# Audio tower on one core: the fourth pair of down products, the second combination, the copy of v and the finish of the older tile change places in the middle steps

## The chip, the cores and the metric

The kernel runs on one core of a Trainium2 chip. The metric is the device time of one execution in microseconds (us); the median of several executions is compared. The engines are named as in the profile: PE (TensorE, matrix products), PEld (its weight loads), DVE (VectorE), ACT (ScalarE), POOL (GpSimd) and SP (SyncE, which here only issues DMAs). Each engine works through its own instructions in order, and semaphores hold an instruction back until another engine has signalled.

## What is computed

The input x is 32 x 256 x 64. Three stages follow each other for each batch of 128 frames (the 256 frames are pooled to 128), and all numbers are float32:

```python
h = _L0_tok_ref(x, L0_tok_blur_kernel)          # max pool, 3-tap blur, max pool by 2
h = h + _L0_attn_ref(_layernorm(h), Wq, bq, Wk, bk, Wv, bv)   # causal attention, 64 wide
h = h + _L0_ffn_ref(_layernorm(h), gamma, beta, Wr, br, W1, b1, W2, b2)
```

with the feed-forward part, a mixture of 8 experts of which each frame uses 2:

```python
logits = einsum('bsd,de->bse', xn, Wr) + br
top_vals, top_idx = top_k(logits, 2); w = softmax(top_vals)
for e in range(8):
    h = gelu(einsum('bsd,dh->bsh', xn, W1[e]) + b1[e])      # 64 -> 128
    y_e = einsum('bsh,hd->bsd', h, W2[e]) + b2[e]           # 128 -> 64
    y = y + y_e * w_full[..., e, None]
```

## The kernel before, in words

The 32 batches are cut into 8 tiles of 4 batches (`J = 4`, so a tile is 4 x 128 = 512 columns). Every expert is computed for every frame, and the weights make all but two of them zero. The work is a software pipeline written by hand: a middle step `step(k)`, for k = 4 to 7, works on five tiles at once: p = k (first normalisation, projections, scores), t = k-1 (softmax, attention, residual, second normalisation), r = k-2 (router and the 8 "up" products with their gelu), d = k-3 (the 4 "down" products, each for a pair of experts) and o = k-4 (the sum is turned back and added to the output). What comes ahead of step 4 and behind step 7 is written out by hand as well. Each engine has its own `step(k)`, and the order of the calls in it is the order in which that engine works.

The names that matter here:

- `up(r, e)` (PE, lines 932 and 933) computes expert e's hidden layer in two products, with the high and the low part of the weight, into one of two PSUM banks, `hidden[e % 2]`. It waits for `g_ready`: the gelu of expert e-2 has to have read the bank.
- `gelu(r, e)` (ACT, line 482) reads that bank and writes `g_sb[r % 2][e]`, for the tile's downs one step later.
- `down(d, q)` (PE, line 946) computes experts 2q and 2q+1, 64 output columns each, side by side in one bank, `expert[q % 2]`. The trace counts 4 matmuls for one down. From the third on it waits for `yw_ready`: `combine` two pairs earlier has read the bank.
- `combine(d, q)` (DVE, line 718) adds the bias and multiplies by the router's weights `w_bc`, which came by DMA. `add_first`, `add_third`, `add_last` (POOL, lines 376, 381, 388) sum the four; `close(o)` (PE, line 1052) turns the sum back; `finish(o)` (DVE, lines 724 and 726) adds it to the tile, and SP stores the tile (line 295).
- `residual(t)` (lines 639, 642) takes the attention's result behind `attend(t)` (PE, line 1013), `moments_2(t)` (lines 650 to 657) its mean and spread. From these POOL makes `rstd2`, and `scale_2(t)` (lines 661 to 668) the input of `turn_x2(t)` (PE, line 960).
- `rank(r)`, `choose(r)`, `weigh(r)` (lines 695, 702) make the router's weights; `turn_w(r)` (PE, line 1041) turns them, and for r = 2 to 5 waits also for `finish` of the same step, since both use the bank `turned`. `take_w(r)` (line 709) copies them out; SP writes them to DRAM (line 300), waits until they have landed, and issues four DMAs that read them back spread over the partitions (`w_bc`, line 304) for `combine` one step later.
- `project(p)` (PE, lines 975 and 977) makes u and v of tile p. `take_v(p)` copies v to `v_sb`: in the middle steps DVE does it (line 623), in the prologue ACT's function of the same name (line 466). `take_x1`, `take_probs`, `take_u` (lines 454, 460, 474) and `take_x2` (line 447) are ACT's other copies. ACT loads a function table (ACT_TABLE_LOAD) ahead of the exps and again ahead of the first gelu of a step.

Of the kernel before, what the change touches and what calls it, by code (L numbers as in the profile page):

```python
# [16 lines left out]
def audio_tower(nc, x, band, rows, attn, w1, w1_cols, w2, out, w_dram):  # L17
# [23 lines left out]
    with ExitStack() as ctx:  # L41
# [204 lines left out]
        def pair_bank(d, q):  # L246
            if d == LAST and q >= 2:
                return scores[:, q - 2]
            return expert[q % 2][:]
# [14 lines left out]
        def live(n):  # L264
            return 0 <= n < TILES
# [154 lines left out]
        def _(act):  # L420
# [16 lines left out]
            def exps(t):  # L437
                if t >= 1:
                    act.wait_ge(probs_turned, t)
                for n, j in enumerate(TURN):  # L440
                    act.wait_ge(least_ready, J * t + n + 1)
                    nc.scalar.activation(probs[:, j], masked[:, j], ACT.Exp, bias=least[t % 2][:, j:j + 1],  # L442
                                         scale=-1.0).then_inc(probs_ready, 1)

            def take_x2(r):
                act.wait_ge(x2_turned, r + 1)
                nc.scalar.activation(x2t[r % 2][:], turned[:], ACT.Copy).then_inc(x2t_ready, 1)

            def take_x1(p):
                act.wait_ge(x1_turned, p + 1)  # L450
                if p >= 1:
                    act.wait_ge(scores_done, p)

                nc.scalar.activation(x1t[:], scores[:, 1, 0:2 * T], ACT.Identity, bias=one[:]).then_inc(x1t_ready, 1)

            def take_probs(t):
                act.wait_ge(probs_turned, t + 1)
                if t >= 1:
                    act.wait_ge(attn_done, t)
                nc.scalar.activation(probs_t[:].rearrange("p j t -> p (j t)"), turned[:], ACT.Copy).then_inc(probs_t_ready, 1)  # L460
# [15 lines left out]
            def gelu(r, e):  # L476
                act.wait_ge(hidden_done, E * r + e + 1)
                if r == 0 and e == 0:
                    act.wait_ge(b1_ready, 1)
                if r >= 2:  # L480
                    act.wait_ge(expert_done, PAIRS * (r - 2) + e // 2 + 1)
                nc.scalar.activation(g_sb[r % 2][e][:], hidden[e % 2][:], ACT.Gelu, bias=b1_f[:, e:e + 1]).then_inc(g_ready, 1)  # L482

            def share_gap(r):
                act.wait_ge(gap_ready, r + 1)
                nc.scalar.activation(tanh_gap[:], gap[:], ACT.Tanh, scale=0.5).then_inc(tanh_ready, 1)

            def step(k):
                p, t, r = k, k - 1, k - 2
                take_x2(r)  # L490
                exps(t)
                take_x1(p)
                take_probs(t)
                gelu(r, 0)
                gelu(r, 1)
                share_gap(r)
                take_u(p)
                for e in range(2, 6):
                    gelu(r, e)
                gelu(r, 6)  # L500
                gelu(r, 7)
# [68 lines left out]
        def _(dve):  # L570
# [48 lines left out]
            def take_v(p):  # L619
                dve.wait_ge(v_done, p + 1)  # L620
                if p >= 2:
                    dve.wait_ge(attn_done, p - 1)
                V.tensor_copy(v_sb[p % 2][:, :, 0:C].rearrange("p (s i) c -> p i s c", s=2),
                              scores[:, 1, 2 * T:4 * T].rearrange("p (i s c) -> p i s c", i=2, s=2)).then_inc(v_ready, 1)
# [12 lines left out]
            def residual(t):  # L637
                dve.wait_ge(attn_done, t + 1)
                V.reciprocal(rsum[:], mixed[:].rearrange("p (j c) -> p j c", j=J)[:, :, C]).then_inc(rsum_ready, 1)
                dve.wait_ge(rsum_ready, t + 1)  # L640
                for j in range(J):
                    last = V.scalar_tensor_tensor(out=h2_all[:, J * t + j], in0=mixed[:, j * T:j * T + C],
                                                  scalar=rsum[:, j:j + 1], in1=h_all[:, J * t + j],
                                                  op0=ALU.mult, op1=ALU.add)
                last.then_inc(h2_ready, 1)

            def moments_2(t):
                dve.wait_ge(h2_ready, t + 1)
                for j in range(J):
                    last = V.bn_stats(stats2[:, j], h2_all[:, J * t + j])  # L650
                last.then_inc(stats2_ready, 1)
                dve.wait_ge(stats2_ready, t + 1)
                for j in range(J):
                    last = V.bn_aggr(mom2[:, j], stats2[:, j])
                last.then_inc(mom2_ready, 1)
                dve.wait_ge(mom2_ready, t + 1)
                V.tensor_scalar(ve2[:], mom2[:, :, 1], 1.0 + EPS, EPS * EPS, ALU.mult, ALU.add).then_inc(ve2_ready, 1)  # L657
# [53 lines left out]
            def combine(d, q):  # L711
                dve.wait_ge(expert_done, PAIRS * d + q + 1)
                dve.wait_ge(w_spread[d % 2][q // 2], 32 * (d // 2 + 1))
                if d >= 1:
                    dve.wait_ge(sum_step, 3 * (d - 1) + (1, 1, 2, 3)[q])
                if d == 0 and q == 0:
                    dve.wait_ge(w2_in, 16)
                V.scalar_tensor_tensor(out=yw[q][:], in0=pair_bank(d, q), scalar=b2_sb[:, q:q + 1],  # L718
                                       in1=w_bc[d % 2][:, q], op0=ALU.add, op1=ALU.mult).then_inc(yw_ready, 1)
# [14 lines left out]
            def step(k):  # L734
                p, t, r, d, o = k, k - 1, k - 2, k - 3, k - 4
                if live(p + 1):
                    moments_1(p + 1)
                rank(r)
                if live(p + 1):
                    variance_1(p + 1)  # L740
                choose(r)
                combine(d, 0)
                take_v(p)
                if live(o):
                    finish(o)
                residual(t)
                weigh(r)
                moments_2(t)
                combine(d, 1)
                take_w(r)  # L750
                scale_2(t)
                combine(d, 2)
                combine(d, 3)
                smallest(p)
# [124 lines left out]
        def _(pe):  # L879
# [44 lines left out]
            def up(r, e):  # L924
                if r == 0 and e % 4 == 0:
                    pe.wait_ge(ffn_w_ready, e // 4 + 1)
                pe.wait_ge(x2t_ready, r + 1)
                if E * r + e >= 2:
                    pe.wait_ge(g_ready, E * r + e - 1)
                elif e == 1:  # L930
                    pe.wait_ge(ffn_w_ready, 2)
                MM(hidden[e % 2][:], w1_hi[:, e], x2t[r % 2][:], start=True, stop=False)  # L932
                MM(hidden[e % 2][:], w1_lo[:, e], x2t[r % 2][:], start=False, stop=True).then_inc(hidden_done, 1)  # L933

            def down(d, q):
                pe.wait_ge(g_ready, E * d + 2 * q + 2)
                if d == 0 and q == 0:
                    pe.wait_ge(h_ready, 5)
                    pe.wait_ge(w2_in, 16)
                if d == LAST and q >= 2:  # L940
                    pe.wait_ge(least_ready, J * TILES)
                    pe.wait_ge(v_ready, TILES)
                elif PAIRS * d + q >= 2:
                    pe.wait_ge(yw_ready, PAIRS * d + q - 1)
                for half in range(2):
                    last = MM(pair_bank(d, q)[half * C:(half + 1) * C], w2_sb[:, 2 * q + half], g_sb[d % 2][2 * q + half][:],  # L946
                              start=True, stop=True)
                last.then_inc(expert_done, 1)
# [126 lines left out]
            def step(k):  # L1075
                p, t, r, d, o = k, k - 1, k - 2, k - 3, k - 4
                down(d, 0)
                down(d, 1)
                logits(r)
                up(r, 0)  # L1080
                turn_x1(p)
                up(r, 1)
                turn_probs(t)
                project(p)
                if live(o):
                    close(o)
                attend(t)
                down(d, 2)
                up(r, 2)
                up(r, 3)  # L1090
                score(p)
                turn_w(r)
                up(r, 4)
                up(r, 5)
                down(d, 3)
                up(r, 6)
                up(r, 7)
                turn_x2(t)
# [156 lines left out]
```

## Time and profile before

| | |
|---|---|
| median of 3 runs | 137.88 us (137.63 to 137.93) |
| profiled execution | 137.85 us, its span 136.1 us |
| PE | busy 128.6 us, 95% of the span |
| DVE | busy 105.9 us, 78% |
| ACT | busy 87.4 us, 64% |
| POOL | busy 57.4 us, 42% |
| middle steps 4 to 7 (52.43 to 103.78) | 12.85, 12.84, 12.83, 12.83 us |
| granted TensorE clock | 1.00, in every slice of the span 9 tenths or more |

The span is what the trace covers; 1.75 us of the execution lie around it. A step is counted from the first matmul of `down(d, 0)` to the next step's. A matmul's start time can be trusted more than its end, because matmuls are pipelined and their ends are modelled: so distances on PE are taken from start to start. Some rows stand for several instructions in a row ("x4").

### The profile page before, as it was taken

How to read it: one execution, taken by the hardware profiler on the slowest of the kernel's cores; microseconds unless marked ns; L12 is line 12 of the kernel's file. 1: busy time of each engine (PE TensorE's matmuls, PEld its weight loads, DVE VectorE, ACT ScalarE, POOL GpSimd, SP SyncE). 2: the span in 40 equal slices, each digit the busy share in tenths (PEclk: the TensorE clock that was granted, in tenths of full speed). 3: DMA queues.
4: the chain of work that ended last, by engine and by line, in shares of the span. 5: the costliest groups of instructions: out<-in, count | busy, mean ns of one | idle time of the engine just before them, and what ended most of it. 6: DMA issues, size and time to landing. Idle time of an engine off the chain costs nothing.

```text
span 136.1 us, 2552 instructions
## 1 busy us (share of the span) xinstructions
PE 128.6 (95%) x664; PEld 76.2 (56%) x664; DVE 105.9 (78%) x532; ACT 87.4 (64%) x160; POOL 57.4 (42%) x64
## 2 busy tenths in 40 slices
PE   6997999799989999999999999999999799979992
PEld 2384665566737444865595558546754655343462
DVE  3269888999995997698899979895987778674571
ACT  4012473678769548985998699779977894815300
POOL 3002752062600639704971584265028306442770
PEclk9999999999999999999999999999999999999999
DMA  3999600000007501920761092139004900956702
GB/s 66 329 222 393 254 5 0 5 0 0 0 5 200 113 9 29 242 77 5 175 143 39 18 244 51 41 86 223 9 7 120 211 21 7 216 136 163 184 5 77
DMA packets 9166, 14.05 MB, mean 103 GB/s; under 512 B 960, under 2 KB 3520, under 8 KB 9152
## 3 DMA queue, kind: packets, MB, share of 16 engines
q1 hardware_dynamic: 8432, 13.12, 36.3%
q10 hardware_dynamic: 720, 0.77, 2.6%
q8 instruction: 6, 0.10, 0.3%
q14 instruction: 8, 0.07, 0.2%
HBM read 12.70 MB, written 1.18 MB: 102 GB/s over the span
## 4 chain that ended last, share of the span: by engine, by line
PE 74%; DVE 14%; issue 5%; POOL 4%; ACT 1%; DVEq 0%; POOLq 0%
PE expert L946 21%; PE hidden L932 12%; PE hidden L933 9%; PE mixed L1013 4%; PE turned L884 4%; PE mixed L1027 2%; PE turned L999 2%; PE scores L987 2%; PE turned L960 2%; PE scores L975 2%; PE scores L977 2%; POOL rstd L338 1%; PE turned L1052 1%; PE expert L895 1%; PE scores L946 1%
## 5 line engine op out<-in xcount | busy, mean ns | idle before, releaser
L482 ACT ACTIVATE g_sb<-hidden,b_f 128x512 f32<-128x512 f32 x64 | 40.6, 684 | 18.2 <-PE hidden L933 18.1
L946 PE MATMUL expert<-g_sb,w_b 128*64 128x512 f32 x120 | 30.4, 610 | 0.5 <-DVE yw L718 0.5
L932 PE MATMUL hidden<-x2t,w_hi 128*128 128x512 f32 x64 | 29.0, 454 | 0.3 <-ACT g_sb L482 0.2
L933 PE MATMUL hidden<-x2t,w_lo 128*128 128x512 f32 x64 | 25.2, 394 | 0.0
L718 DVE SCALAR_TENSOR_TENSOR yw<-expert,w_b,w_bc 128x512 f32<-128x512 f32 x30 | 21.9, 747 | 4.0 <-PE expert L946 3.2
L932 PEld LDWEIGHTS hidden<-x2t,w_hi 128*128 128x128 f32 x64 | 12.1, 189 | 14.6 <-issue 13.4
L358 POOL TENSOR_TENSOR rstd<-ve,minus_half 128x4 f32<-128x4 f32 x8 | 8.1, 1009 | 28.7 <-DVE ve L657 28.7
L376 POOL TENSOR_TENSOR y<-yw 128x512 f32<-128x512 f32 x8 | 10.3, 1291 | 10.2 <-DVE split L668 8.3
L338 POOL TENSOR_TENSOR rstd<-ve,minus_half 128x4 f32<-128x4 f32 x8 | 9.1, 1136 | 9.8 <-DVE ve L617 9.8
L933 PEld LDWEIGHTS hidden<-x2t,w_lo 128*128 128x128 f32 x64 | 12.1, 190 | 0.8
L946 PEld LDWEIGHTS expert<-g_sb,w_b 128*64 128x64 f32 x120 | 6.8, 135 | 10.2 <-issue 7.0
L381 POOL TENSOR_TENSOR y<-y,yw 128x512 f32<-128x512 f32 x8 | 10.2, 1277 | 3.6 <-DVE yw L718 2.7
L344 POOL TENSOR_TENSOR centred<-h_all,mom 128x256 f32<-128x256 f32 x7 | 4.3, 616 | 17.4 <-DVE mom L610 17.4
L442 ACT ACTIVATE probs<-masked,least 128x128 f32<-128x128 f32 x32 | 10.2, 391 | 1.8 <-DVE least L633 1.7
L388 POOL TENSOR_TENSOR y_sum<-y,yw 128x512 f32<-128x512 f32 x7 | 8.9, 1272 | 3.7 <-DVE yw L718 2.9
L442 ACT ACT_TABLE_LOAD x6 | 7.7, 1283 | 1.9 <-DVE least L633 1.8
L1013 PE MATMUL mixed<-v_sb,probs_t 128*128 128x65 f32 x64 | 8.2, 271 | 0.7 <-ACT probs_t L460 0.7
L1013 PEld LDWEIGHTS mixed<-v_sb,probs_t 128*128 128x128 f32 x64 | 7.8, 192 | 1.5 <-ACT probs_t L460 1.5
L584 DVE TENSOR_TENSOR y_all<-x_sb 128x1024 f32<-128x1024 f32 (+1 forms) x5 | 5.5, 1096 | 3.9 <-DMA x_sb<-in_x 3.9
L482 ACT ACT_TABLE_LOAD x6 | 7.7, 1283 | 0.1
L633 DVE CUSTOM_DVE_ANT_0 masked<-scores,mask 128x128 f32<-128x128 f32 x32 | 7.3, 284 | 0.4 <-PE scores L987 0.3
L1027 PEld LDWEIGHTS mixed<-wr_hl,x2t 128*128 128x128 f32 x32 | 4.2, 190 | 5.3 <-issue 4.5
(145 smaller groups left out, 226.5 us busy)
## 6 DMA issues: line engine op xcount, KB each, us to landing
w_bc<-w_dram SPq DMA_DIRECT2D x30, 256.0 KB, 4.6
x_sb<-in_x SPq DMA_DIRECT2D x3, 768.0 KB, 7.6
out<-h_all SPq DMA_DIRECT2D x7, 128.0 KB, 1.9
x_sb<-in_x SPq DMA_DIRECT2D x2, 384.0 KB, 5.0
w_bc<-w_dram ACTq DMA_DIRECT2D x2, 256.0 KB, 5.5
w_cols_sb<-in_w_cols SPq DMA_DIRECT2D x1, 260.0 KB, 9.9
w_b<-in_w SPq DMA_DIRECT2D x1, 258.0 KB, 9.5
w_sb<-in_w SPq DMA_DIRECT2D x1, 256.0 KB, 6.1
```

What stands on the lines that cost most here:

```text
L338: nc.gpsimd.tensor_tensor(rstd1[n % 2][:], ve1[:], minus_half[:], ALU.pow).then_inc(rstd1_ready, 1)
L358: nc.gpsimd.tensor_tensor(rstd2[:], ve2[:], minus_half[:], ALU.pow).then_inc(rstd2_ready, 1)
L376: nc.gpsimd.tensor_tensor(y01[:], yw[0][:], yw[1][:], ALU.add).then_inc(sum_step, 1)
L381: nc.gpsimd.tensor_tensor(y012[:], y01[:], yw[2][:], ALU.add).then_inc(sum_step, 1)
L388: nc.gpsimd.tensor_tensor(y_sum[:], y012[:], yw[3][:], ALU.add).then_inc(sum_step, 1)
L442: nc.scalar.activation(probs[:, j], masked[:, j], ACT.Exp, bias=least[t % 2][:, j:j + 1], scale=-1.0).then_inc(probs_ready, 1)
L482: nc.scalar.activation(g_sb[r % 2][e][:], hidden[e % 2][:], ACT.Gelu, bias=b1_f[:, e:e + 1]).then_inc(g_ready, 1)
L718: V.scalar_tensor_tensor(out=yw[q][:], in0=pair_bank(d, q), scalar=b2_sb[:, q:q + 1], in1=w_bc[d % 2][:, q], op0=ALU.add, op1=ALU.mult).th ...
L932: MM(hidden[e % 2][:], w1_hi[:, e], x2t[r % 2][:], start=True, stop=False)
L933: MM(hidden[e % 2][:], w1_lo[:, e], x2t[r % 2][:], start=False, stop=True).then_inc(hidden_done, 1)
L946: last = MM(pair_bank(d, q)[half * C:(half + 1) * C], w2_sb[:, 2 * q + half], g_sb[d % 2][2 * q + half][:], start=True, stop=True)
L1013: last = MM(mixed[:, j * T:j * T + C + 1], probs_t[:, j], v_sb[t % 2][:, j], start=True, stop=True)
```

## The change

Only the middle steps change, on three engines. On PE, `down(d, 3)` moves from behind `up(r, 5)` to directly behind `down(d, 2)`, so that the ups 4, 5, 6 and 7 follow each other. On DVE, `combine(d, 1)` moves up directly behind `combine(d, 0)`; `residual(t)` and `moments_2(t)` come next; `finish(o)` and `weigh(r)` come behind them; the copy of v is gone from DVE and is made by ACT, between `take_probs(t)` and the first gelu. No instruction is added or taken away in total; what lies ahead of step 4 and behind step 7 stays as it is. Below line 493 the changed kernel's line numbers are one higher, up to `combine`'s step on DVE.

```diff
@@ -491,6 +491,7 @@
                 exps(t)
                 take_x1(p)
                 take_probs(t)
+                take_v(p)
                 gelu(r, 0)
                 gelu(r, 1)
                 share_gap(r)
@@ -740,13 +741,12 @@
                 combine(d, 0)
-                take_v(p)
+                combine(d, 1)
+                residual(t)
+                moments_2(t)
                 if live(o):
                     finish(o)
-                residual(t)
                 weigh(r)
-                moments_2(t)
-                combine(d, 1)
                 take_w(r)
                 scale_2(t)
                 combine(d, 2)
@@ -1086,13 +1086,13 @@
                 attend(t)
                 down(d, 2)
+                down(d, 3)
                 up(r, 2)
                 up(r, 3)
                 score(p)
                 turn_w(r)
                 up(r, 4)
                 up(r, 5)
-                down(d, 3)
                 up(r, 6)
                 up(r, 7)
                 turn_x2(t)
```

PE in step 4, from `turn_w` on, before (L932 with L933 is one up; `g_sb_6` and `g_sb_7` are the inputs of `down(d, 3)`):

```order
L1041 MATMUL turned<-ident,w_sb 32x128
L932 MATMUL hidden<-x2t,w_hi 128x512
L933 MATMUL hidden<-x2t,w_lo 128x512
L932 MATMUL hidden<-x2t,w_hi 128x512
L933 MATMUL hidden<-x2t,w_lo 128x512
L946 MATMUL expert<-g_sb_6,w_b 64x512
L946 MATMUL expert<-g_sb_7,w_b 64x512
L932 MATMUL hidden<-x2t,w_hi 128x512
L933 MATMUL hidden<-x2t,w_lo 128x512
L932 MATMUL hidden<-x2t,w_hi 128x512
L933 MATMUL hidden<-x2t,w_lo 128x512
```

The same place with the change, up to `turn_x2`:

```order
L1041 MATMUL turned<-ident,w_sb 32x128
L932 MATMUL hidden<-x2t,w_hi 128x512
L933 MATMUL hidden<-x2t,w_lo 128x512
L932 MATMUL hidden<-x2t,w_hi 128x512
L933 MATMUL hidden<-x2t,w_lo 128x512
L932 MATMUL hidden<-x2t,w_hi 128x512
L933 MATMUL hidden<-x2t,w_lo 128x512
L932 MATMUL hidden<-x2t,w_hi 128x512
L933 MATMUL hidden<-x2t,w_lo 128x512
L960 MATMUL turned<-ident,split 128x128 x4
```

The down that stood between the second and the third of these four ups is gone from there; it now stands ahead of `up(r, 2)`.

DVE in step 4, from the first combination to `take_w`, before:

```order
L718 SCALAR_TENSOR_TENSOR yw<-expert,w_b,w_bc 128x512
L623 COPY v_sb<-scores 128x2x2x64
L724 TENSOR_TENSOR o_part<-turned,h_all 128x256
L726 TENSOR_TENSOR h_all<-turned,o_part 128x256
L639 RECIPROCAL rsum<-mixed 128x4
L642 SCALAR_TENSOR_TENSOR h_all<-mixed,rsum,h_all 128x64 x4
L695 SCALAR_TENSOR_TENSOR hot_w<-tanh_gap,hot 128x64
L702 TENSOR_TENSOR w_sb<-hot_w 128x4x8
L650 BN_STATS stats<-h_all 128x6 x4
L654 BN_AGGR mom<-stats 128x2 x4
L657 TENSOR_SCALAR ve<-mom 128x4
L718 SCALAR_TENSOR_TENSOR yw<-expert,w_b,w_bc 128x512
```

The same place with the change:

```order
L719 SCALAR_TENSOR_TENSOR yw<-expert,w_b,w_bc 128x512 x2
L640 RECIPROCAL rsum<-mixed 128x4
L643 SCALAR_TENSOR_TENSOR h_all<-mixed,rsum,h_all 128x64 x4
L651 BN_STATS stats<-h_all 128x6 x4
L655 BN_AGGR mom<-stats 128x2 x4
L658 TENSOR_SCALAR ve<-mom 128x4
L725 TENSOR_TENSOR o_part<-turned,h_all 128x256
L727 TENSOR_TENSOR h_all<-turned,o_part 128x256
L696 SCALAR_TENSOR_TENSOR hot_w<-tanh_gap,hot 128x64
L703 TENSOR_TENSOR w_sb<-hot_w 128x4x8
L710 TENSOR_SCALAR w_t<-turned 32x128
```

The router's weights `w_sb` stood ahead of the second moments and now stand behind them and behind the two additions of `finish`; both combinations stand ahead of the residual.

ACT in step 4, between the copy of the turned probabilities and the first gelu (a piece of the difference):

```order
 L454 ACTIVATE x1t<-scores,one 128x256
 L460 ACTIVATE probs_t<-turned 128x512
+L466 ACTIVATE v_sb<-scores 128x2x2x64
 L482 ACT_TABLE_LOAD
 L482 ACTIVATE g_sb_0<-hidden,b_f 128x512
```

The copy of v comes in ahead of the table load, and so ahead of all eight gelus of the step.

## Rows read from the trace of the kernel before

**Rows 1.** Engines by stretch, step 6: us, busy of each engine (instructions), clock, DMA, GB/s

```profile
78.12:90.95 12.83, 12.83 (x75) 7.98 (x77) 11.31 (x64) 10.73 (x20) 7.06 (x7) 1.00 0.36 96
```

**Rows 2.** Timeline of PE in step 6: start, duration, line, output<-input, count

```profile
78.05 1.94 PE L946 MATMUL expert<-g_sb,w_b 128*64 128x512 f32 x8
...
87.17 0.28 PE L1041 MATMUL turned<-ident,w_sb 128*32 128x128 f32 x1
87.21 0.48 PE L932 MATMUL hidden<-x2t,w_hi 128*128 128x512 f32 x1
87.53 0.39 PE L933 MATMUL hidden<-x2t,w_lo 128*128 128x512 f32 x1
...
87.99 0.40 PE L933 MATMUL hidden<-x2t,w_lo 128*128 128x512 f32 x1
88.31 1.08 PE L946 MATMUL expert<-g_sb,w_b 128*64 128x512 f32 x4
...
89.66 0.39 PE L933 MATMUL hidden<-x2t,w_lo 128*128 128x512 f32 x1
```

**Rows 3.** Timeline of ACT in step 6; in brackets its idle time before, and who ended it

```profile
82.87 1.28 ACT L482 ACT_TABLE_LOAD   x1
...
85.42 0.38 ACT L474 ACTIVATE ut<-scores 128x256 f32<-128x256 f32 x1
86.17 1.27 ACT L482 ACTIVATE g_sb<-hidden,b_f 128x512 f32<-128x512 f32 x2 [0.37 <-PE hidden L933]
87.96 1.27 ACT L482 ACTIVATE g_sb<-hidden,b_f 128x512 f32<-128x512 f32 x2 [0.52 <-PE hidden L933]
...
91.25 0.60 ACT L447 ACTIVATE x2t<-turned 128x512 fp32r<-128x512 f32 x1
```

**Rows 4.** Timeline behind the last step, ups 2 to 5 of the last tile

```profile
121.15 0.50 PE L932 MATMUL hidden<-x2t,w_hi 128*128 128x512 f32 x1
...
121.92 0.69 ACT L482 ACTIVATE g_sb<-hidden,b_f 128x512 f32<-128x512 f32 x1 [2.95 <-PE hidden L933]
...
122.75 0.47 PE L932 MATMUL hidden<-x2t,w_hi 128*128 128x512 f32 x1
...
123.33 0.47 PE L932 MATMUL hidden<-x2t,w_hi 128*128 128x512 f32 x1
...
123.64 0.39 PE L933 MATMUL hidden<-x2t,w_lo 128*128 128x512 f32 x1
```

**Rows 5.** Timeline of DVE in step 6

```profile
83.20 0.42 DVE L623 COPY v_sb<-scores 128x256 f32<-128x256 f32 x1
83.66 0.42 DVE L724 TENSOR_TENSOR o_part<-turned,h_all 128x256 f32<-128x256 f32 x1
...
84.50 0.18 DVE L639 RECIPROCAL rsum<-mixed 128x4 f32<-128x4 f32 x1
...
85.56 0.23 DVE L695 SCALAR_TENSOR_TENSOR hot_w<-tanh_gap,hot 128x64 f32<-128x64 f32 x1
85.82 0.21 DVE L702 TENSOR_TENSOR w_sb<-hot_w 128x32 f32<-128x32 f32 x1
85.93 0.60 DVE L650 BATCH_NORM_STATS2 stats<-h_all 128x6 f32<-128x64 f32 x4
...
87.08 0.75 DVE L718 SCALAR_TENSOR_TENSOR yw<-expert,w_b,w_bc 128x512 f32<-128x512 f32 x1
```

**Rows 6.** Timeline behind the last step: the router's last weights and PE's load of them

```profile
119.14 0.21 DVE L702 TENSOR_TENSOR w_sb<-hot_w 128x32 f32<-128x32 f32 x1
...
119.40 0.10 PEld L1041 LDWEIGHTS turned<-ident,w_sb 128*32 128x32 f32 x1 [1.12 <-DVE w_sb L702]
```

**Rows 7.** One line's DMAs: L304's first two of step 4; then L300's landing time

```profile
L304 SPq DMA_DIRECT2D w_bc<-w_dram x2: 585/596/608, 64.1 to 64.7; - x2
...
DMA to landing us min/median/max: 4.3/4.5/4.8
```

```profile
DMA to landing us min/median/max: 1.4/1.4/3.0
```

## The prediction, made before the changed kernel was run

> **What bounds the kernel now.** I first read the page: PE is busy for 95% of the span and the chain that ended last lies on PE for 74% of it. Then the engines by stretch for the four middle steps: in each of them PE is busy for the whole 12.83 to 12.85 us, at a granted clock of 1.00, which is the 2.4 GHz level, while ACT is busy for 10.73 us and DVE for 11.31 [rows 1]. So in these steps PE has no wait at all. An edit there can only gain by giving PE less to do, and it loses as soon as it makes PE wait. Last I read the timelines of PE, ACT and DVE in step 6, and one place behind the steps where the ups do stand in the order that the change makes.
>
> **What the change takes from PE.** Before, `down(d, 3)` stands alone between up 5 and up 6. From the second product of up 5 to that of up 6 the starts are 87.99 and 89.66, 1.67 us apart [rows 2]. Two ups in a row have theirs at 87.53 and 87.99, 0.46 apart [rows 2]. A lone down so costs 1.21. Behind another down it costs what 8 matmuls take more than 4: 1.94 - 1.08 = 0.86 [rows 2]. The saving is 0.35 per step, if nothing makes PE wait. It is the price of going from the full-width products to the half-width ones and back.
>
> The Trainium skill, "TensorEngine Tiling (Array Packing)", Key Properties, says that a change of tiling mode drains TensorE; the change removes one such trip per step, and if this were all, the time would fall by the 0.35 per step above. The same page, PSUM Bottleneck, says that tiling speeds TensorE up but not the emptying of PSUM, for which both ScalarE and VectorE should be used; the change works against that, since it moves the copy of v to ACT and packs the ups.
>
> **What the lone down covered.** There are two banks for the ups, so up 6 has to wait for gelu 4. Before, the down lay in that wait. I walk step 6 forward with the change.
>
> - Until `attend` nothing on PE moves. The down behind `down(d, 2)` shifts ups 2 and 3, the score and `turn_w` by 0.86: `turn_w` could start at 87.17 + 0.86 = 88.03 [rows 2]. The bank for it is free: `combine(d, 1)` now ends about 83.95, and PE needs the bank only behind `attend` and `down(d, 2)`, after 84.5.
> - Gelu 2 starts at 86.17 + 0.86 = 87.03, gelu 3 0.59 behind it (two take 1.27, one 0.68), and ends at 88.3 [rows 3]. Ups 4 and 5 have both in time.
> - Up 4 starts with `turn_w` or 0.04 behind it, its second product 0.32 later (87.21, 87.53), and its gelu 0.43 behind that (87.96) [rows 2, 3]. The gelu takes 0.69, and the product that waited for it starts 0.14 after its end (121.92 + 0.69 = 122.61, then 122.75) [rows 4]. From up 4's start to up 6's that makes 0.32 + 0.43 + 0.69 + 0.14 = 1.58. The trace of before has the same pattern once, in ups 2 to 5 of the last tile: 121.15 to 122.75, 1.60 [rows 4]. Without a wait it would be 0.32 + 0.46 + 0.23 = 1.01. PE loses 0.57 ahead of up 6.
> - Up 7 waits for gelu 5, 0.58 after up 6 and not 0.46 (122.75, 123.33): 0.12 more. After such a wait the second product starts 0.31 after the first (123.33, 123.64) and not 0.23: 0.08 more [rows 4].
>
> The waits sum to 0.57 + 0.12 + 0.08 = 0.77 per step. They are certain as long as ACT takes 0.69 for a gelu. The bounds from the nearest rows: 0.57 alone, if up 7 lost nothing, and 0.60 + 0.20 = 0.80 by the pattern of rows 4. I take 0.77.
>
> **What the change of DVE's order does.** DVE had the copy of v and `finish` between 83.20 and 84.50, where `residual` started as `attend` ended [rows 5]. Now one combination of 0.75 stands there, so `residual` still waits for `attend` and starts at 84.50. The moments' first instruction can start when the last residual is written, about 85.60, where `hot_w` started before (85.56). From it to the next operation is 87.08 - 85.93 = 1.15, then come `finish` with 84.50 - 83.66 = 0.84 and `hot_w` and `w_sb` with 85.82 + 0.21 - 85.56 = 0.47 [rows 5]. So `w_sb` is ready at 85.60 + 1.15 + 0.84 + 0.47 = 88.06, 2.03 later than before. PE's load of it starts 0.05 after it is written (119.35, 119.40) [rows 6]: 88.11, against the 88.03 at which PE would come to it. That is a wait of 0.08 ahead of `turn_w`, and ups 4 to 7 are queued behind it. Its bounds are 0 and 0.2, since it is a difference of two chains of a dozen rows each; `finish`, for which `turn_w` waits too, is done before `w_sb`. I take 0.08.
>
> **What is free.** The copy of v costs ACT about 0.4 (`take_u` of the same size takes 0.38, DVE took 0.42) [rows 3, 5]. v is there by 83.20, when DVE copied it at once, and ACT came free at 82.87 [rows 3, 5]; so the table load and all behind it slip by about 0.75, `take_u` to an end of 86.55. Gelu 2 has its input only at 87.03, and up 2 starts 0.32 + 0.43 ahead of that, at 86.28, up 3 at 86.8 and the score 0.5 later; gelus 0 and 1, which stand ahead of `take_u`, end by 86.2. The cover is the shift by the down; without it up 3 would come at 85.95, before gelu 1 is done, and the copy would cost PE some 0.3. At the step's end up 7's second product starts at 88.15 + 1.58 + 0.58 + 0.31 = 90.62, its gelu at 91.05 and `take_x2` behind that at 91.65 instead of 91.25, 0.4 later where PE's next step begins 0.50 later [rows 3]: so the exps and the next probabilities lose nothing. `scale_2`, three operations of the copy's size (0.42), starts behind `w_t` about 88.7, ends by 90.0, and PE wants it at 90.85. `combine(d, 2)`, `combine(d, 3)` and `smallest` behind it, and POOL's `add_first`, which waits for `scale_2`, slip by less than the step grows. `finish` ended by 84.5 and ends at 87.6 now, so SP's store of tile o goes out 3 us later, shortly ahead of the router's weights in the same queue; that is rival C.
>
> **The sum.** Per step -0.35 + 0.77 + 0.08 = +0.50, for four steps +2.0. Behind them PE sets the time again and its order is unchanged, so I expect all of it at the end: 137.85 + 2.0 = 139.85 us. The profiled execution's 137.85 is 0.03 below the median, which changes nothing. With the lower bounds (0.57 and 0) it is 4 x 0.22 = 0.88, 138.7; with the upper ones (0.80 and 0.2) 4 x 0.65 = 2.6, 140.45.
>
> **Rivals.**
>
> - A, **faster**. PE runs through: the ups don't wait, and the trip between the two widths is saved in each step, 4 x -0.35 = -1.4, 136.45 us. It is decided at up 6: gelu 4 would have to be over by 89.0, that is within 0.15 us of its start. For it speaks that ACT has 2.1 us of idle time in a step [rows 1]; against it that this idle time is not where it is needed, and that rows 4 show the wait in this kernel. The skill's rule on the drain, told above, leads to this case. Chance 0.06.
> - B, **no change**. The waits are about as large as the saving: 137.6 to 138.1 us. It would take waits of 0.35 per step, below the lower bound of 0.57, for example if DVE's and ACT's new order gave PE something back behind the steps. Chance 0.04.
> - C, **slower still, by the router's weights**. `w_t` came behind the combination of 87.08, from about 87.75 on, and now comes behind `turn_w`, at 88.11 + 0.28 + 0.03 = 88.42; `w_bc` is likewise 0.67 later, and the step gets only 0.50 longer. At its tightest `w_bc` landed at 64.7 + 4.8 = 69.5, and `combine(d, 0)`, which ended just ahead of the copy at 83.20 less one step of 12.84, could start about 69.6: a slack of 0.1 [rows 5, 7]. The change takes 0.17 of it; the 0.55 that DVE now waits ahead of `residual` cover that. But if the write to DRAM, now shortly behind the store on the same queue, took its longest 3.0 and not 1.4 [rows 7], `residual`, `w_sb` and `turn_w` would be late by 1.6 + 0.07 - 0.55 = 1.1 in one to three steps: 140.95 to 143.15 us. Chance 0.10.
>
> **How the numbers follow.** The forecast has a chance of 0.80. From about 138.9 (just above both lower bounds) to 141.0 (the upper bounds and the mild end of C) lies a little more than 0.8. A measurement of this kernel can tell about 0.2% from no change, 0.28 us: faster 0.06 (A), the same 0.04 (B), slower 0.90 (the forecast and C).
>
> **What the profile after would show.** Right: middle steps of about 13.3 us; PE idle for about 0.6 ahead of up 6 and 0.1 ahead of up 7, put down to ACT's gelu; two downs in a row there as one group of 8 matmuls; up 4's start to up 6's 1.6; the load of `w_sb` waiting for DVE by a tenth; no wait ahead of ups 2 to 5 or the score. The saving of the lone down is wrong if the distance around the merged downs is not 0.35 less than the two lone ones together. What would make the forecast wrong: steps of 12.5 us (A), a PE wait for DVE of 0.3 or more ahead of `turn_w`, or DVE waiting for `w_bc` (C), or the tail taking up the delay.

## The result, and the profile after

The changed kernel took 139.86 us (139.39 to 140.15, 4 runs), the kernel before in the same comparison 137.75 us: a ratio of 1.0151, 95% interval 1.0117 to 1.0186. The forecast was 139.85 us. The profiled execution took 139.96 us, its span 138.2 us; the four middle steps are in the view of engines by stretch, with the same columns as [rows 1]:

```profile
52.02:65.79 13.77, 13.03 (x74) 8.14 (x73) 10.72 (x60) 11.21 (x21) 6.92 (x8) 1.00 0.36 87
65.79:79.13 13.34, 12.94 (x75) 8.03 (x74) 10.87 (x61) 11.13 (x21) 7.07 (x8) 1.00 0.37 92
79.13:92.47 13.34, 12.94 (x74) 8.02 (x73) 10.87 (x61) 11.12 (x21) 7.05 (x8) 1.00 0.36 92
92.47:105.81 13.34, 12.94 (x75) 8.04 (x74) 9.98 (x52) 11.12 (x21) 4.85 (x5) 1.00 0.31 80
```

PE is no longer busy from end to end: steps 5 to 7 last 13.34 us and PE works 12.94 of them. The clock is 1.00 throughout, so none of the loss is the clock's. Step 4 is longer than the others by 0.43, which the sum didn't have. (By the first matmul of their first down, the middle steps of the kernel before run from 52.36 to 103.71; the stretches given for it ahead of the prediction are cut 0.07 later, which leaves their lengths as they are.)

The timeline of PE in step 6, the place of [rows 2]:

```profile
85.47 1.94 PE L946 MATMUL expert<-g_sb,w_b 128*64 128x512 f32 x8
87.34 0.50 PE L932 MATMUL hidden<-x2t,w_hi 128*128 128x512 f32 x1
...
89.14 0.28 PE L1041 MATMUL turned<-ident,w_sb 128*32 128x128 f32 x1
89.25 0.47 PE L932 MATMUL hidden<-x2t,w_hi 128*128 128x512 f32 x1
89.56 0.40 PE L933 MATMUL hidden<-x2t,w_lo 128*128 128x512 f32 x1
89.79 0.39 PE L932 MATMUL hidden<-x2t,w_hi 128*128 128x512 f32 x1
90.02 0.40 PE L933 MATMUL hidden<-x2t,w_lo 128*128 128x512 f32 x1
90.82 0.47 PE L932 MATMUL hidden<-x2t,w_hi 128*128 128x512 f32 x1 [0.40 <-ACT g_sb L482]
91.13 0.40 PE L933 MATMUL hidden<-x2t,w_lo 128*128 128x512 f32 x1
91.40 0.47 PE L932 MATMUL hidden<-x2t,w_hi 128*128 128x512 f32 x1
91.71 0.39 PE L933 MATMUL hidden<-x2t,w_lo 128*128 128x512 f32 x1
```

The two downs are one group of 8 matmuls, 1.87 from its start to up 2's. Up 4 starts at 89.25 and up 6 at 90.82, 1.57 apart where 1.58 was expected; the bracket names the gelu (it says 0.40 and not 0.57, since the matmul before it is drawn 0.40 long, where the next one can start 0.23 behind it). Up 7 follows 0.58 later. What PE waits for is in the timeline of ACT, the place of [rows 3]:

```profile
84.21 0.39 ACT L466 ACTIVATE v_sb<-scores 128x256 f32<-128x256 f32 x1 [0.28 <-PE scores L977]
84.62 1.28 ACT L482 ACT_TABLE_LOAD   x1
85.91 1.27 ACT L482 ACTIVATE g_sb<-hidden,b_f 128x512 f32<-128x512 f32 x2
...
87.17 0.38 ACT L474 ACTIVATE ut<-scores 128x256 f32<-128x256 f32 x1
88.11 1.27 ACT L482 ACTIVATE g_sb<-hidden,b_f 128x512 f32<-128x512 f32 x2 [0.56 <-PE hidden L933]
89.99 1.27 ACT L482 ACTIVATE g_sb<-hidden,b_f 128x512 f32<-128x512 f32 x2 [0.61 <-PE hidden L933]
91.56 1.27 ACT L482 ACTIVATE g_sb<-hidden,b_f 128x512 f32<-128x512 f32 x2 [0.31 <-PE hidden L933]
```

ACT too waits, ahead of each of the last three pairs of gelus, 0.56, 0.61 and 0.31: the two engines take turns, and neither is the bound by itself. The copy of v costs ACT 0.39 and a wait of 0.28 for `project`; ACT is free at 87.55 and gets gelu 2's input at 88.11, so the copy is hidden. DVE, the place of [rows 5]:

```profile
85.58 0.18 DVE L640 RECIPROCAL rsum<-mixed 128x4 f32<-128x4 f32 x1 [0.62 <-PE mixed L1013]
85.80 0.86 DVE L643 SCALAR_TENSOR_TENSOR h_all<-mixed,rsum,h_all 128x64 f32<-128x64 f32 x4
86.69 0.60 DVE L651 BATCH_NORM_STATS2 stats<-h_all 128x6 f32<-128x64 f32 x4
...
88.87 0.22 DVE L703 TENSOR_TENSOR w_sb<-hot_w 128x32 f32<-128x32 f32 x1
```

`w_sb` is written at 89.09 and PE turns it at 89.14, so `turn_w` does wait a little: it starts 0.67 behind the score and up 4 0.11 behind it, against 0.64 and 0.04 before [rows 2]. In step 4, DVE's row of the first two combinations shows what the others don't have:

```profile
57.60 1.41 DVE L719 SCALAR_TENSOR_TENSOR yw<-expert,w_b,w_bc 128x512 f32<-128x512 f32 x2 [1.08 <-DMA w_bc<-w_dram]
```

The spread weights are 1.08 late. On PE this shows in two places of step 4: `down(d, 2)` starts 1.07 behind `attend` instead of 0.93, as it waits for the first combination, and `turn_w` 0.98 behind the score instead of 0.67:

```profile
62.47 0.28 PE L1041 MATMUL turned<-ident,w_sb 128*32 128x128 f32 x1 [0.26 <-DVE w_sb L703]
```

Before, the weights were 0.58 late in this step, and it cost nothing (12.85 against 12.83):

```profile
57.44 0.75 DVE L718 SCALAR_TENSOR_TENSOR yw<-expert,w_b,w_bc 128x512 f32<-128x512 f32 x1 [0.58 <-DMA w_bc<-w_dram]
```

### The profile page after: what moved, and what is told of

The parts are those of the page before. It is cut to its first block, busy times and chain, and to the rows that moved or that the text cites. A ratio compares the mean times of both kernels' runs of the same rounds, so it can differ in the third digit from the quotient of the medians.

```text
span 138.2 us, 2552 instructions
## 1 busy us (share of the span) xinstructions
PE 128.2 (93%) x664; PEld 76.1 (55%) x664; DVE 104.3 (76%) x528; ACT 88.9 (64%) x164; POOL 57.4 (42%) x64
## 4 chain that ended last, share of the span: by engine, by line
PE 54%; DVE 21%; DMA 9%; issue 8%; POOL 4%; ACT 3%; SPq 0%; DVEq 0%; POOLq 0%
PE expert L946 14%; PE hidden L932 9%; PE hidden L933 6%; DMA x_sb<-in_x 3%; DMA w_bc<-w_dram 3%; PE mixed L1013 3%; DMA w_dram<-w_t 2%; PE turned L999 2%; PE mixed L1027 2%; ACT g_sb L482 2%; DVE h_all L643 2%; DVE stats L605 2%; DVE yw L719 2%; PE turned L960 2%; DVE h_all L599 2%
## 5 line engine op out<-in xcount | busy, mean ns | idle before, releaser
L932 PE MATMUL hidden<-x2t,w_hi 128*128 128x512 f32 x64 | 29.2, 456 | 1.9 <-ACT g_sb L482 1.8
L946 PE MATMUL expert<-g_sb,w_b 128*64 128x512 f32 x120 | 29.5, 606 | 0.5 <-DVE yw L719 0.5
L933 PE MATMUL hidden<-x2t,w_lo 128*128 128x512 f32 x64 | 25.2, 394 | 0.0
L932 PEld LDWEIGHTS hidden<-x2t,w_hi 128*128 128x128 f32 x64 | 12.0, 188 | 15.5 <-issue 14.6
L376 POOL TENSOR_TENSOR y<-yw 128x512 f32<-128x512 f32 x8 | 10.3, 1289 | 12.6 <-DVE split L669 10.7
L933 PEld LDWEIGHTS hidden<-x2t,w_lo 128*128 128x128 f32 x64 | 12.1, 190 | 0.7
L673 DVE TENSOR_TENSOR lg_part<-mixed,br_f 128x32 f32<-128x32 f32 x8 | 1.5, 188 | 8.1 <-PE mixed L1027 8.1
```

The lines of the kernel that those rows point to most:

```text
L376: nc.gpsimd.tensor_tensor(y01[:], yw[0][:], yw[1][:], ALU.add).then_inc(sum_step, 1)
```

## The experiments

The question was which part makes the loss, and whether the lone down really was the cover. The theory: an up can't start sooner than 1.58 behind the up two places ahead of it, whose gelu has to empty the bank. So each second gap between ups wants 0.57 of other work, and the rest of the loss is `w_sb`. The rivals: DVE's new order or ACT's copy makes the loss, or the wait ahead of up 6 has another cause. All times are medians; "before" was timed beside each, with medians of 137.74 to 137.99 us. The steps are read from PE's timeline, from one step's first down to the next.

**The three parts, each alone on the kernel before.** First the new place of the down:

```diff
                 down(d, 2)
+                down(d, 3)
                 up(r, 2)
...
                 up(r, 5)
-                down(d, 3)
                 up(r, 6)
```

> The kernel before with the fourth pair of downs directly behind the third, and nothing else of the change. That down waits for combine(d, 1), which here still stands behind the residual and ends at 87.83 in the trace of before, against 85.25 at which PE would come to the down. My theory: PE waits about 2.7 us in each of the four steps ahead of down(d, 3), and then pays the wait ahead of up 6 as well: +3.1 per step, about 150.4 us. A rival, that the early combination of the change only tidies DVE and is not needed for the new place of the down: +0.4 per step, 139.5 us.

It took 156.66 us (ratio 1.138, 1.133 to 1.143). The timeline of PE in step 6 of this kernel:

```profile
92.95 1.08 PE L946 MATMUL expert<-g_sb,w_b 128*64 128x512 f32 x4
96.53 1.08 PE L946 MATMUL expert<-g_sb,w_b 128*64 128x512 f32 x4 [2.51 <-DVE yw L718]
97.54 0.79 PE L932 MATMUL hidden<-x2t,w_hi 128*128 128x512 f32 x1
```

and its stretches (whole steps 4 and 5, then 2 us pieces of step 5):

```profile
51.89:67.87 15.98, 13.08 (x74) 7.93 (x73) 11.12 (x62) 10.83 (x20) 6.88 (x8) 1.00 0.30 75
67.87:86.60 18.73, 15.83 (x74) 9.27 (x74) 11.59 (x66) 10.84 (x20) 7.39 (x8) 0.82 0.27 67
...
75.00:77.00 2.00, 0.29 (x2) 0.00 (x0) 1.90 (x15) 0.62 (x3) 0.00 (x0) 1.00 0.19 66
...
79.00:81.00 2.00, 2.00 (x5) 1.10 (x4) 0.00 (x0) 0.03 (x1) 0.00 (x0) 0.50 0.00 0
```

Step 4 took 15.98, which is 12.84 + 3.14: the early combination is needed for the new place of the down. Steps 5 to 7 took 18.73, 17.48 and 17.52, together 5.8 more than three times 15.98, and there the granted clock fell from 1.00 to 0.50, the lower level of 1.2 GHz, after PE had waited 2.51 us; in step 6 the first product of the up behind the wait is drawn 0.79 long and not 0.50. That I had not expected. The Trainium skill, "TensorE: Matmul & The Clock Gate", Part 1, says that the chip sets this clock by how busy TensorE has been; the stretches agree.

The copy of v alone, into ACT's step and out of DVE's:

```diff
                 take_probs(t)
+                take_v(p)
                 gelu(r, 0)
...
                 combine(d, 0)
-                take_v(p)
```

> The kernel before with only the copy of v moved from DVE to ACT. My theory says that the shift by the moved down is what hides this copy: without it gelu 1 ends at 86.17, up 3 would come at 85.97 and starts at 86.31 instead, which puts +0.35 to +0.42 on each of the four steps: about 139.4 us, with a wait of PE for ACT's gelu ahead of up 3. The rival, that ACT's 2.1 us of idle time per step take the copy in: 137.8 us, no wait.

It took 139.33 us (ratio 1.0098, 1.0069 to 1.0127), each step 13.25 or 13.26: +0.42 as expected. But in steps 5 to 7 the wait stands one up earlier than I had written, ahead of up 2. PE's timeline in step 6:

```profile
84.85 1.08 PE L946 MATMUL expert<-g_sb,w_b 128*64 128x512 f32 x4
86.17 0.48 PE L932 MATMUL hidden<-x2t,w_hi 128*128 128x512 f32 x1 [0.25 <-ACT g_sb L482]
```

Up 2 needs gelu 0, and starts 1.32 behind the down instead of 1.01. In the changed kernel it starts 1.87 behind, which covers this. ACT's idle 2 us per step did not take the copy in. In step 4 the spread weights were 1.27 late, and PE waited ahead of `down(d, 2)` for the first combination instead:

```profile
58.66 1.08 PE L946 MATMUL expert<-g_sb,w_b 128*64 128x512 f32 x4 [0.26 <-DVE yw L719]
```

Up 2 then starts 1.01 behind the down, without a wait: the one wait stands in the place of the other, and the step takes 13.26 all the same.

DVE's order alone (v stays on DVE, behind the second combination):

```diff
                 combine(d, 0)
+                combine(d, 1)
                 take_v(p)
+                residual(t)
+                moments_2(t)
                 if live(o):
                     finish(o)
-                residual(t)
                 weigh(r)
-                moments_2(t)
-                combine(d, 1)
```

> The kernel before with only DVE's new order (both combinations first, then residual, moments, finish, weigh; v still copied by DVE, behind the second combination). PE's order is that of before, so it comes to turn_w at 87.17, and w_sb is ready only at 88.06. My theory: a wait of 0.94 ahead of turn_w in each step, +3.8 in all, 141.6 us: alone the new order of DVE costs more than the whole change does, since in the whole change the moved down covers it. The rival, that the order of DVE is free since DVE has idle time: 137.8 us.

It took 141.86 us (ratio 1.0273, 1.0238 to 1.0309), steps of 13.79, 13.77, 13.90 and 13.77. PE's timeline in step 6, the longest; in the others the bracket says 0.80 to 0.82:

```profile
88.08 0.71 PE L987 MATMUL scores<-x1t,ut 64*128 64x128 f32 x8
89.72 0.28 PE L1041 MATMUL turned<-ident,w_sb 128*32 128x128 f32 x1 [0.92 <-DVE w_sb L702]
```

So alone the three parts cost about 19, 1.3 and 3.9 us, and together 2.1: the parts don't add. The moved down is what covers the other two, and the early combination is what lets the down move.

**The whole change, with `finish` and `weigh` at their old places.**

```diff
                 combine(d, 1)
-                residual(t)
-                moments_2(t)
                 if live(o):
                     finish(o)
+                residual(t)
                 weigh(r)
+                moments_2(t)
```

> The changed kernel with finish(o) and weigh(r) back at their places of before: both combinations, finish, residual, weigh, moments. w_sb is then ready about 2 us ahead of turn_w. My theory, by the traces: the wait of 0.08 to 0.11 ahead of turn_w goes in all four steps, and with it the 0.43 that the first of them loses where the router's spread weights land late; the wait of 0.57 ahead of up 6 stays. About 0.4 to 0.75 below the changed kernel: 139.1 to 139.4 us. The rival, that DVE's order makes most of the loss: near 137.9 us.

It took 139.42 us (ratio 1.0110, 1.0078 to 1.0142). That is 1.4 us over the kernel before timed beside it, where the changed kernel lay 2.1 over its own; the two intervals overlap, so the medians hardly tell the two apart. The steps are 13.29, 13.26, 13.25 and 13.25, so 0.09 of the 13.34 belongs to `turn_w`'s wait (here it starts 0.64 behind the score and up 4 0.05 behind it). The ups of step 6 in PE's timeline:

```profile
88.47 0.28 PE L1041 MATMUL turned<-ident,w_sb 128*32 128x128 f32 x1
88.52 0.48 PE L932 MATMUL hidden<-x2t,w_hi 128*128 128x512 f32 x1
...
90.10 0.47 PE L932 MATMUL hidden<-x2t,w_hi 128*128 128x512 f32 x1 [0.40 <-ACT g_sb L482]
```

The wait ahead of up 6 is the same, 1.58 from start to start. Its step 4 says nothing of late weights, since in this profile they came on time.

**The gelu made shorter.** The changed kernel with gelus 4 and 5 on half of their columns. It leaves out the other half, so it shows only where the time goes:

```diff
-nc.scalar.activation(g_sb[r % 2][e][:], hidden[e % 2][:], ACT.Gelu, ...
+n = N // 2 if 2 <= r <= LAST - 2 and e in (4, 5) else N
+nc.scalar.activation(g_sb[r % 2][e][:, 0:n], hidden[e % 2][:, 0:n], ACT.Gelu, ...
```

> The changed kernel, but in the middle steps gelu 4 and gelu 5 work on the first 256 of 512 columns only, so the second half of these two experts' hidden values is left as an earlier tile wrote it. A gelu of 256 columns should take about 0.47 us instead of 0.69 (ACT's copies take 0.38 to 0.45 at 256 columns). My theory, that up 6 and up 7 wait for the gelus of two experts earlier and for nothing else: up 6 starts 0.22 earlier, up 7 another 0.12, so each middle step is 0.34 shorter, 13.0 instead of 13.34, and the whole 1.4 us shorter: 138.5 us. If the wait had another cause (the weights' load, the bank's write), the steps stay at 13.34 and the time at 139.9.

It took 138.36 us (ratio 1.0030, 1.0014 to 1.0045), steps of 13.01, 13.00, 13.00 and 13.03. Its ACT and PE:

```profile
88.94 0.94 ACT L483 ACTIVATE g_sb<-hidden,b_f 128x256 f32<-128x256 f32 x2 [0.61 <-PE hidden L934]
```

```profile
88.19 0.47 PE L933 MATMUL hidden<-x2t,w_hi 128*128 128x512 f32 x1
...
89.55 0.47 PE L933 MATMUL hidden<-x2t,w_hi 128*128 128x512 f32 x1 [0.19 <-ACT g_sb L483]
...
90.09 0.39 PE L933 MATMUL hidden<-x2t,w_hi 128*128 128x512 f32 x1
```

PE did the same work in the same order, and steps 5 to 7 are 0.31 to 0.34 shorter than 13.34. Up 6 starts 1.36 behind up 4 instead of 1.57, as much earlier as the gelu is shorter (0.47 instead of 0.68), and up 7 follows after 0.54 instead of 0.58, which is no more than the 0.31 and 0.23 that up 6's two products take. A cause that is not the gelu would have left the distance at 1.57.

**The cover moved.** The kernel of the fourth experiment with the score behind up 5:

```diff
                 up(r, 3)
-                score(p)
                 turn_w(r)
                 up(r, 4)
                 up(r, 5)
+                score(p)
                 up(r, 6)
```

> The kernel of s4_router_early with score(p) moved from behind up 3 to behind up 5 on PE. My theory: every second gap between ups needs about 0.57 us of other work, the score (0.67) is such work and turn_w (0.1) is not enough. So the wait moves: none ahead of up 6 and up 7, one of 0.47 ahead of up 4 and 0.12 ahead of up 5; the steps stay at 13.25 and the time at 139.4 us. The rival, that the wait belongs to the end of the step, where ACT is behind: the wait ahead of up 6 stays, and a second one comes in ahead of up 4, 13.7 per step, 141.3 us. A second rival, that the score covers more there than it did: 12.9 per step, 138 us.

It took 139.30 us (ratio 1.0097, 1.0074 to 1.0120), steps of 13.21 to 13.22. PE's timeline:

```profile
87.51 0.27 PE L1041 MATMUL turned<-ident,w_sb 128*32 128x128 f32 x1
88.07 0.47 PE L932 MATMUL hidden<-x2t,w_hi 128*128 128x512 f32 x1 [0.29 <-ACT g_sb L482]
...
89.28 0.71 PE L987 MATMUL scores<-x1t,ut 64*128 64x128 f32 x8
89.92 0.50 PE L932 MATMUL hidden<-x2t,w_hi 128*128 128x512 f32 x1
```

The wait has moved ahead of up 4 and is gone ahead of up 6. The score covers a wait in either place, but there are two gaps and only one such piece.

**Two attempts at a faster version.** The piece that can be moved is `close(o)`. It gets the bank `mixed`, free behind the residual, and goes behind up 3, the score behind up 5; the merged downs and the early combination stay. DVE makes v again, `weigh` comes behind the residual, `finish` behind `scale_2`, and the store behind the spread. `turn_w` no longer waits for `finish`; the next step's router product does. PE's part, against the changed kernel:

```diff
                 project(p)
-                if live(o):
-                    close(o)
                 attend(t)
                 down(d, 2)
                 down(d, 3)
                 up(r, 2)
                 up(r, 3)
-                score(p)
+                if live(o):
+                    close(o)
                 turn_w(r)
                 up(r, 4)
                 up(r, 5)
+                score(p)
                 up(r, 6)
```

> An attempt to keep the saving of the merged downs and cover the ups: the two downs together behind attend, the sum turned back in the bank mixed behind up 3 (0.46 of work) with turn_w, and the score (0.67) between up 5 and up 6; on DVE both combinations, v, residual, weigh, moments, take_w, scale_2, finish; SP stores behind the spread. If each second gap needs 0.57 us of cover, both gaps have it now, and a step keeps most of the 0.35 that the lone down cost: 12.5 to 12.7 us per step, 136.7 to 137.3 us in all, faster than before. The rival: ACT's own chain from gelu 7 over x2t, the table load and the exps to turn_probs has only some 0.1 us of slack, so it takes the place of the gelu wait, and the steps stay at 12.8: 137.8 us.

It took 138.52 us (ratio 1.0051, 1.0033 to 1.0069): faster than the change by 1% of the time, slower than before, and slower than I expected. The waits for the gelus of ups 6 and 7 are gone, but the steps are 13.03 or 13.04. PE's timeline:

```profile
88.80 0.72 PE L985 MATMUL scores<-x1t,ut 64*128 64x128 f32 x8
89.44 0.50 PE L932 MATMUL hidden<-x2t,w_hi 128*128 128x512 f32 x1
...
90.47 0.60 PE L958 MATMUL turned<-ident,split 128*128 128x128 f32 x4
91.27 1.94 PE L946 MATMUL expert<-g_sb,w_b 128*64 128x512 f32 x8 [0.20 <-DVE yw L718]
```

From the first matmul of `turn_x2` to the next down it is 0.80 instead of 0.53: that down needs the bank of `combine(d, 2)`, which `finish` had pushed back, a releaser that I had not thought of. The next kernel moves `finish` behind `combine(d, 3)`:

```diff
                 scale_2(t)
-                if live(o):
-                    finish(o)
                 combine(d, 2)
                 combine(d, 3)
+                if live(o):
+                    finish(o)
```

> The kernel of s7_close_mixed with finish(o) on DVE moved behind combine(d, 3). There PE waited 0.27 in each step ahead of the first down of the next step, for combine(d, 2), which stood behind finish. My theory: this wait goes and nothing else becomes late, so a step takes 13.03 - 0.27 = 12.76 us instead of 12.83 before, and the whole 0.3 us less than before: 137.6 us. The rival: smallest(p), now 0.0 to 0.1 later, or ACT's exps behind it, set the next turn_probs, and the step stays at 12.9 or more: 138.2 us.

It took 138.01 us against 137.74 (ratio 1.0007, 0.9987 to 1.0027): no difference from before. Steps of 13.28, 12.94, 12.76 and 12.85. Step 6 is what the theory gives. Step 4 had weights 1.0 late, and PE waited 0.44 for the first combination. In steps 5 and 7 the projection starts up to 0.2 late, which agrees with the rival: in step 5 ACT's table load ahead of the exps starts at 66.50 and waits 0.20 for `smallest(p)`, which writes `least` on DVE.

So at best, in step 6, 0.07 of the 0.35 is left. `turn_w`, nearly free behind the score (0.04 from its start to up 4's [rows 2]), costs 0.11 to 0.14 behind `close`, up 5 loses 0.1 by gelu 3, and the slack on the other engines is gone. None of these kernels beats the one before.

**The first middle step.** The changed kernel again:

> The changed kernel once more, beside the others on one chip, for the size of the loss in its first middle step. My theory: the steps 5, 6 and 7 take 13.34 us again, and step 4 takes 13.34 plus what the spread weights are late beyond the 0.62 us that DVE waits ahead of the residual anyway: a wait of DVE of 1.08 in the first profile went with 13.77. A wait below 0.6 would go with a step of about 13.35. The whole 139.4 to 140.2 us. The rival, that the first step is longer for another reason: 13.77 again, whatever DVE waits for its weights.

It took 139.71 us (ratio 1.0136, 1.0106 to 1.0167), steps of 13.72, 13.33, 13.34 and 13.34, and in step 4 the wait of DVE is 1.01:

```profile
57.56 1.41 DVE L719 SCALAR_TENSOR_TENSOR yw<-expert,w_b,w_bc 128x512 f32<-128x512 f32 x2 [1.01 <-DMA w_bc<-w_dram]
```

Twice, then, the loss is about the lateness less the 0.62 that DVE has to spare: 1.08 with 0.43 over 13.34, 1.01 with 0.38. The half-gelu kernel has the same order on DVE, its weights were on time in step 4, and its step 4 is 13.01 against 13.00. In step 7 the weights of the changed kernel were 0.32 late, less than the 0.62, and the step took 13.34 like the others. That speaks against another reason in the first step.

Why the weights are late there is open. It starts with the write of the router's weights to DRAM one step earlier, which lies ahead of everything that was changed; its landing time in each profile:

```profile
DMA to landing us min/median/max: 3.4/3.4/3.4
```

That is 3.4 us in the changed kernel (issued at 49.20), 3.0 in the kernel before, and between 1.4 and 3.4 in the others, with the same instructions ahead of it. The lateness goes with it: the five profiles in which the write landed within 2.0 us show no wait of DVE for its weights in step 4, and the six with 2.8 to 3.4 us show one of 0.58 to 1.27.

## Where the prediction was right and where not, point by point

- **The bound.** PE had no wait before, so only its own work and new waits would count. The experiments bear it out: in each profile the steps grow or shrink by what PE's starts show.
- **The lone down saves 0.35.** The merged downs take 1.87 to up 2's start, where the single down took 1.01: the second costs 0.86, as summed, against 1.21 for the lone one, and a step without waits would be 12.48. The Trainium skill, "TensorEngine Tiling (Array Packing)", Key Properties, says that a change of tiling mode drains TensorE; this 0.35 agrees, though no run here tells a drain from another cost of the change. The same page of the Trainium skill, PSUM Bottleneck, says that tiling speeds TensorE up but not the emptying of PSUM. The trace agrees in part: up 6 waits for ACT to empty its bank, but ACT idles 0.31 to 0.61 ahead of the gelus too, so the wait comes from the chain of up, gelu and next up through one bank, and not from an ACT that is always busy.
- **The ups lose 0.77.** Steps of 13.25 with `w_sb` early give 13.25 - 12.48 = 0.77, and the starts give the same without that sum: 1.57 and not 1.01 to up 6, 0.58 and not 0.46 to up 7, and 0.31 and not 0.23 inside up 7, in all 0.76. The place, ahead of up 6 and 7, the mechanism and the size were right; the half gelu and the moved score show that it is the gelu's length and the missing cover.
- **`turn_w` waits 0.08.** 0.09, by 13.34 against 13.25.
- **v is free on ACT, thanks to the shift.** Right, and 0.42 per step without it; but the prediction's remark on what the copy would cost without the shift missed: it named up 3 and 0.3, and it is up 2, for gelu 0, with up 3 behind it. The expectation had the size, and the same wrong up.
- **The rest of DVE, POOL and SP loses nothing.** Right in steps 5 to 7. **In step 4 this step failed:** rival C's mechanism, late spread weights that delay the residual, set in there by 0.43 and 0.38. I had bounded it for steps 5 to 7, by the store that now goes out shortly ahead of the weights. There the store does go out about 1 us ahead of the write, but the write lands in 1.4 us for steps 5 and 6, as before, and in 1.9 for step 7, where the wait of 0.32 costs nothing. The store isn't needed for that wait either: with `finish` at its old place (the fourth experiment) it was 0.34. I had written that the tightest slack was 0.1 and that DVE's 0.55 would cover the change; but the row of before in which DVE waited for weights in step 4 was not in my sum.
- **The total.** In the profiled executions the four steps take 53.79 against 51.35, 2.44 more and not 2.0, and step 4 begins 0.34 earlier (at 52.02 and not at 52.36). That start is no gain of the change: what lies ahead of step 4 is the same in all these kernels, and in the ten profiles other than that of before step 4 begins between 51.83 and 52.17, so the profile of before is the late one; why is open. These two cancel by chance, so the agreement to 0.01 us is better than the sum was; the sum itself was short by 0.4.

## What to carry to other kernels

An instruction that stands alone between two groups and costs a change of mode may be paying for a wait: before merging it with its like, count what is left between a product and the next one into the same bank (here 1.58 from start to start for up, gelu and signal, against 1.01 of work). Idle time of an engine, summed over a step, doesn't say that it can take more work: ask where in the step the idle time lies and which input ends it. Parts of a change that cover each other don't add up, so time each alone as well as the whole before keeping or dropping it.

## What the runs showed of the hardware that I had not expected

- With the moved down alone, PE waited 2.5 us in each step, and the granted clock fell from 1.00 to 0.50 for 3 to 7 us around the end of that wait in three of the four steps, and not in the first. Waits of 0.80 to 0.92 us, in the kernel with DVE's order alone, left it at 1.00. At a clock of 1.00 the moved down alone would have lost some 12.6 us and not 18.7, an estimate from its first step (4 x 3.14).
- The landing of one and the same 16 KB write to DRAM varies between 1.4 and 3.4 us from one kernel's profile to the next, and whether the first step that uses it grows depends on the kernel: 0.58 late cost nothing before, 1.27 took the place of another wait with the copy of v alone, and 1.08 cost 0.43 in the changed kernel.
- `turn_w` between the score and an up costs PE 0.04 us where nothing waits (from the score's start to the next up's it is 0.68 with `turn_w` between and 0.64 without), and between the transposes of `close` and an up 0.11 to 0.14. That it hides in a change of mode behind the score is not shown.
